# A recurrence with attention woven between its steps: new order of the preparation, new slots in the loop

## The diff under test

In the preparation ScalarE does a pair's copies of the keys (`stacked`) and the next pair's squares before most of the exponentials of tile 0, which came first before; a pair's `kev` is between them. The first chunks of tile 0's attention are taken a pair or two earlier (`CHUNKS`), its queries in pair 1 and not 2, and the 14 products per pair that only occupied TensorE (`fill`) are gone. TensorE projects both tiles of the next pair ahead of the scores. On VectorE `scaled` follows the last subtraction of the keys. In the loop the constants put pieces into other slots, the probabilities have three buffers and not two, the store is cut into one add per slot, the turn and square of the attention's output stand ahead of `post`, and two of VectorE's chains are cut elsewhere.

```diff
-CHUNKS = {3: (0, 1), 4: (2, 3), 5: (4,), 6: (5,), 7: (6,)}
+CHUNKS = {2: (0,), 3: (1,), 4: (2, 3), 5: (4,), 6: (5,), 7: (6,)}
-O_TURN = [0, 1]
-O_SQUARE = 1
-HEADS = [2, 3, 6, 7, 8, 9, 10]
+O_TURN = (60, 62)
+O_SQUARE = 63
+HEADS = (2, 3, 4, 7, 8, 9, 10)
-LOG_GUESS = 29
+LOG_GUESS = (29, 30)
-XO = [68, 69]
+XO = (69, 70)
-STORE = [52, 8]
+STORE = (52, 53, 8, 9)
-UNIT_AT = (-3, -2, -1, 2, 3, 4, 5, 6, 8, 9, 10, 14, 15, 17, 18, 19, 21, 22, 24, 25, 27, 28, 29, 30, 32, 33, 34, 35,
-      36, 38, 48, 49)
-EXP_AT = (-2, 0, 1, 3, 4, 5, 6, 7, 9, 10, 12, 16, 17, 18, 20, 21, 22, 23, 26, 27, 28, 29, 30, 31, 33, 34, 35, 37, 38,
-      41, 50, 53)
-CHUNK_AT = (5, 5, 5, 6, 6, 6, 8, 8, 9, 9, 10, 10, 12, 12, 12, 13, 18, 19, 19, 19, 20, 20, 20, 21, 23, 23, 24, 24, 24,
-      25, 25, 25, 29, 29, 29, 30, 30, 31, 31, 32, 33, 33, 33, 34, 34, 34, 35, 35, 40, 40, 40, 41, 41, 41, 42, 42, 55,
-      55, 56, 56, 56, 57, 57, 57)
-FILL_1 = (2, 3, 4, 5, 10, 14, 15, 16, 20, 23, 24, 26, 27, 37, 46, 47, 48, 51, 52, 53, 54, 55, 56, 59, 63)
-EARLY_FILL = (4, 14, 25, 48)
+UNIT_AT = (-3, -1, 0, 1, 2, 3, 4, 5, 6, 8, 9, 10, 14, 15, 17, 18, 19, 21, 22, 24, 25, 27, 28, 29, 30, 31, 32, 33, 34,
+      35, 36, 38)
+EXP_AT = (-2, 0, 1, 2, 3, 4, 5, 6, 7, 9, 10, 12, 16, 17, 18, 20, 21, 22, 23, 26, 27, 28, 29, 30, 31, 32, 33, 34, 35,
+      37, 38, 41)
+CHUNK_AT = (4, 4, 4, 5, 5, 8, 8, 8, 9, 12, 12, 12, 13, 13, 15, 16, 16, 16, 19, 19, 19, 20, 21, 22, 22, 24, 25, 26, 26,
+      26, 26, 27, 28, 29, 29, 29, 32, 33, 33, 33, 34, 35, 36, 36, 36, 37, 37, 40, 40, 40, 41, 42, 43, 43, 43, 44, 47,
+      47, 48, 49, 52, 52, 52, 53)
+FILL_1 = (2, 3, 5, 6, 12, 13, 15, 16, 18, 19, 20, 22, 23, 26, 27, 36, 46, 47, 48, 51, 52, 53, 54, 55, 58, 59, 63)
+EARLY_FILL = (25,)
...
# ScalarE, prepare(m, left)
-                chunks = CHUNKS.get(m, ())
-                for kc in chunks:
-                    first_exp(kc, 0)
-                    first_exp(kc, 1)
-                    if left and kc == chunks[0]:
-                        sums(m + 1)
-                    first_exp(kc, 2)
-                    first_exp(kc, 3)
...
+                stacked(m, 0, 0)
+                if left:
                     sums(m + 1)
+                stacked(m, 1, 0)
+                stacked(m, 0, 1)
+                if left == 2:
+                    normal(m + 2, 0)
+                stacked(m, 1, 1)
+                if left == 2:
+                    normal(m + 2, 1)
...
+                ks = [(kc, u) for kc in CHUNKS.get(m, ()) for u in range(4)]
                 for e in range(2):
+                    if left:
+                        squares(m + 1, e)
+                    if ks:
+                        first_exp(*ks[e])
...
+                kev(m, 0)
...
+                for kc, u in ks[2:]:
+                    first_exp(kc, u)
...
-                        wait(act, s["pv_pe"], 8 * i + gb - 1)
-                    a.activation(probs[:, gb % 2, j, :], s_bank[u % 2][:, :], ACT.Exp).then_inc(s["p_a"], 1)
+                        wait(act, s["pv_pe"], 8 * i + gb - 2)
+                    a.activation(probs[(8 * i + gb) % 3][:, j, :], s_bank[u % 2][:, :], ACT.Exp).then_inc(s["p_a"], 1)
...
# VectorE, prepare(m, left)
                 for e in range(2):
-                    if left:
-                        scaled(m + 1, e)
                     dve.wait_ge(s["k1_a"], 2 * m + e + 1)
...
                     dve.wait_ge(s["k2_a"], 2 * m + e + 1)
                     v.tensor_tensor(stack[e][:, :, 5, :], rest[e][:].rearrange("p (h d) -> p h d", h=H),
                                     stack[e][:, :, 3, :], ALU.subtract).then_inc(s["k3_v"], 1)
+                    if left:
+                        scaled(m + 1, e)
...
# TensorE, prepare(m, left)
                 if m:
-                    stacks(m - 1, 1)
-                chunks = CHUNKS.get(m, ())
-                for kc in chunks:
-                    first_chunk(kc, between if kc == chunks[0] else lambda part: None)
-                if not chunks:
-                    between(0)
-                    between(1)
+                    for half in range(2):
+                        stacks(m - 1, 1, half)
+                if left:
+                    norms(m + 1)
+                    for e in range(2):
+                        project(m + 1, e)
+                ks = [(kc, u) for kc in CHUNKS.get(m, ()) for u in range(4)]
+                for k in ks[0:2]:
+                    first_scores(*k)
+                for half in range(2):
+                    stacks(m, 0, half)
+                    if left == 2:
+                        turns(m + 2, half)
...
-                if left:
-                    pe.wait_ge(s["ss2_a"], m + 2)
-                    for _ in range(PREP_FILL):
-                        fill(t_bank, 0, 4, True)
-                if left == 2 and m > 0:
-                    turns(m + 2)
-                stacks(m, 0)
...
+                for n, k in enumerate(ks):
+                    first_outputs(*k)
+                    if n + 2 < len(ks):
+                        first_scores(*ks[n + 2])
```

More of the change, by code:

```diff
@@ L90, in parts @@
         post(n + 2, t + LEAD - TOK)
-Q1 = [-12, -11]
+Q1 = (-12, -11)
 QR = -10
@@ L97 @@
 Q3 = -8
-QT = [-6, -5]
-QE = [-5, -4]
-QE_V = [-4, -3]
+QT = (-6, -5)
+QE = (-5, -4)
+QE_V = (-4, -3)
 O_COPY = 58
-O_TURN = [0, 1]
-O_SQUARE = 1
-HEADS = [2, 3, 6, 7, 8, 9, 10]
+O_TURN = (60, 62)
+O_SQUARE = 63
+HEADS = (2, 3, 4, 7, 8, 9, 10)
 Z_TURN = 11
 Z_COPY = 11
-WO = [12, 13]
+WO = (12, 13)
 X_SQUARE = 13
@@ L117 @@
 BN = 26
-LOG_GUESS = 29
+LOG_GUESS = (29, 30)
 LOG_TANH = 30
-LOG_FIX = [31, 32]
+LOG_FIX = (31, 32)
 NORM = 36
-T2 = [37, 38]
+T2 = (37, 38)
 T2_TURN = 39
@@ L125 @@
 T2_COPY = 39
[L126 to L131, removed]
+F1 = (40, 41, 42, 43, 44, 45, 46, 47)
+Y1 = (44, 48)
+Y1_SQUARE = (45, 49)
+Y1_TURN = (45, 48, 48, 48, 49, 49, 50, 51)
+Y1_COPY = (48, 51)
+F2 = (50, 51, 52, 53, 54, 55, 56, 57)
 Y2 = 58
@@ L137 @@
 MOB2_TANH = 65
-XO = [68, 69]
+XO = (69, 70)
 XO_TURN = 71
 XO_COPY = 71
-Q_PE = [20, 23]
+Q_PE = (20, 23)
 Q_BIAS = 24
@@ L145 @@
 Q_FACTOR = 36
-Q_SCALE = [41, 42]
+Q_SCALE = (41, 42)
 G_HEADS = 8
@@ L269, in build @@
             DC * 2 * D, 2 * D, 2 * D, 4 * D, 2 * D, D, D, 2 * D, D, 3 * D)
-        y1st = sb("y1st", [P, 4 * D])
+        spare_buf = sb("spare_buf", [P, 8 * D])
+        y1st = spare_buf[:, 0:4 * D]
+        probs = tuple(buf.rearrange("p (j n) -> p j n", j=QUAD)
+                      for buf in (xp_buf[:, 0:8 * D], xp_buf[:, 8 * D:16 * D], spare_buf[:]))
         wkv = wkv.rearrange("p (c n) -> p c n", c=DC)
@@ L273, in build @@
         t1sq = t1sq.rearrange("p (e c t) -> p e c t", e=2, c=DC)
-        y = tuple(buf.rearrange("p (e n) -> p e n", e=2) for buf in (y0, y1st[:]))
+        y = tuple(buf.rearrange("p (e n) -> p e n", e=2) for buf in (y0, y1st))
         bns = y[0][:, 0, 0:6 * TILES].rearrange("p (i n) -> p i n", n=6)
@@ L627, in logs, with normal @@
                 a.activation(scal[:, 6, o:o + n], scal[:, 5, o:o + n], ACT.Tanh).then_inc(s["st_a"], 1)
-            def normal(m):
-                if m == 2:
+            def normal(m, e):
+                if m == 2 and e == 0:
                     act.wait_ge(s["st_g"], 4)
[L633 to L637, removed]
+                i = 2 * m + e
+                wait(act, s["t1_pe"], i - 1)
+                a.activation(xn[:, e, :], x_all[:, i, :], ACT.Identity, bias=beta_all[:, i:i + 1],
+                             scale=alpha_all[:, i:i + 1]).then_inc(s["xn_a"], 1)
             def modulated(m):
@@ L688, in first_exp, with stacked @@
                 a.activation(probs0[:, u % 2, :], s_bank[u % 2][:, :], ACT.Exp).then_inc(s["p_a"], 1)
+            def stacked(m, e, part):
+                src, a0, a1, ready, done = ((kf, 0, 3, "f_v", "k1_a"), (rest, 3, 5, "r1_v", "k2_a"))[part]
+                act.wait_ge(s[ready], 2 * m + e + 1)
+                if part == 0:
+                    wait(act, s["kst_pe"], 4 * m + 2 * e - 2)
+                v_h = src[e][:].rearrange("p (h o d) -> p h o d", h=H, o=1)
+                a.activation(stack[e][:, :, a0:a1, :], v_h.broadcast_to([P, H, a1 - a0, HD]), ACT.Copy)\
+                    .then_inc(s[done], 1)
             def prepare(m, left):
@@ L714, in prepare @@
                 for e in range(2):
[L715 to L719, removed]
-                    att(0, Q2)
[L721 to L725, removed]
@@ L726, in prepare @@
-                if left:
[L727 to L731, removed]
+                    if left:
+                        squares(m + 1, e)
+                    if ks:
+                        first_exp(*ks[e])
+                if m == 1:
+                    att(0, Q2)
+                kev(m, 0)
+                if m == 1:
                     for at in QE:
                         att(0, at)
-                kev(m, 0)
+                for kc, u in ks[2:]:
+                    first_exp(kc, u)
@@ L741, in _ @@
             norms(0)
-            normal(1)
+            for e in range(2):
```

(149 more changed lines are left out.)

32 lines of the change are left out of this document (11 added, 21 removed).

## What the kernel has to compute

```python
# x (2, 1024, 256), cond (2, 256); H = 16 heads of 16, FF = 1024
# block 1: a transformer layer in hyperbolic space
xm = expmap0(layer_norm(logmap0(x)) * (1 + sc_msa) + sh_msa)
q, k, v = (to_heads(plin(xm, w, b)) for w, b in ...)         # plin(x) = expmap0(logmap0(x) @ w + b)
attn = softmax(einsum('bhqd,bhkd->bhqk', logmap0(q), logmap0(k)) / sqrt(HD))
out_h = expmap0(einsum('bhqk,bhkd->bhqd', attn, logmap0(v)))
x1 = mobius_add(x, expmap0(g_msa * logmap0(plin(from_heads(out_h), w_o, b_o))))
xm = expmap0(layer_norm(logmap0(x1)) * (1 + sc_mlp) + sh_mlp)
ff = plin(plin(xm, w_f1, b_f1), w_f2, b_f2)
x = x + mobius_add(x1, expmap0(g_mlp * logmap0(ff)))
# block 2: a recurrence over the 1024 positions
for t in range(1024):
    h = tanh(x[:, t] @ Wx + b + h @ Wh)
    hs[:, t] = h
return x + hs
```

## The kernel as it stood

| | us |
|---|---|
| median of 3 runs (lowest, highest) | 1335.07 (1334.02, 1347.42) |
| the profiled execution: time, span | 1334.03, 1332.1 |
| first tanh of the recurrence begins at | 240.4 |
| TensorE matmul busy in the span | 1147.2 |
| VectorE, ScalarE, GpSimd busy | 622.1, 664.8, 402.6 |
| granted TensorE clock, mean; 80 to 100 us; 160 to 180 us | 0.955; 0.83; 0.51 |
| four projection products (L1305) at 84.16 us, at 88.88 us | 3.62, 1.80 |
| one step of the recurrence near 1300 us, with nothing beside it but clock products | 1.01 |

### Its profile

How to read it: one execution, slowest core, us unless ns; L and a number is a source line. 1 busy time by engine, 2 the same in 40 slices (tenths; PEclk the granted TensorE clock), 3 DMA queues, 4 the chain that set the end, 5 groups by cost and what they waited for, 6 DMA issues and landing times.

```text
span 1332.1 us, 76946 instructions
## 1 busy us (share of the span) xinstructions
PE 1147.2 (86%) x35149; PEld 755.9 (57%) x35149; DVE 622.1 (47%) x2423; ACT 664.8 (50%) x2211; POOL 402.6 (30%) x1104
## 2 busy tenths in 40 slices
PE   5888787899998898989898988898988888977787
PEld 3455465656565656566656665656565656643333
DVE  5765623445454445454545454545454545343332
ACT  2566665555555555555555554555555545422211
POOL 4622124323333333332323232333333332222100
PEclk9888868999999999999999999999999999985999
DMA  6200000000000000000000000000000000000000
GB/s 179 80 1 1 2 6 3 12 6 15 6 15 6 15 6 15 5 15 4 17 4 16 4 16 4 16 4 17 4 16 4 16 4 10 10 9 8 5 9 6
DMA packets 16186, 19.79 MB, mean 15 GB/s; under 512 B 3570, under 2 KB 14962, under 8 KB 15860
## 3 DMA queue, kind: packets, MB, share of 16 engines
q1 hardware_dynamic: 13824, 12.59, 3.3%
q10 hardware_dynamic: 2036, 2.27, 0.6%
HBM read 10.66 MB, written 2.10 MB: 10 GB/s over the span
## 4 chain that ended last, share of the span: by engine, by line
PE 60%; DVE 16%; ACT 11%; issue 7%; POOL 4%; DMA 0%; ACTq 0%; DVEq 0%; POOLq 0%
PE bank L1532 28%; DVE bank L1204 10%; PE bank L1443 7%; PE bank L1421 7%; PE bank L1459 7%; ACT hist L862 7%; PE bank L1305 2%; PE bank L1274 2%; DVE work L1213 1%; PE bank L1286 1%; PE bank L1280 1%; PE bank L1521 1%; POOL scal L425 1%; PE bank L1548 1%; ACT xp_buf L782 1%
## 5 line engine op out<-in xcount | busy, mean ns | idle before, releaser
L1532 PE MATMUL bank<-wh,hist 128*16 128x64 f32 x16384 | 440.8, 225 | 119.4 <-ACT hist L862 101.5
L1204 DVE STREAM_TRANSPOSE bank<-bank 128x64 f32<-128x64 f32 x1024 | 271.3, 265 | 564.6 <-PE bank L1532 560.9
L1532 PEld LDWEIGHTS bank<-wh,hist 128*16 128x16 f32 x16384 | 260.1, 97 | 341.3 <-ACT hist L862 317.5
L862 ACT ACTIVATE hist<-bank 128x4 f32<-128x4 f32 x1024 | 178.3, 174 | 551.2 <-DVE bank L1204 548.8
L782 ACT ACTIVATE xp_buf<-bank 128x512 f32<-128x512 f32 x480 | 283.5, 593 | 7.2 <-PE bank L1459 7.1
L1459 PE MATMUL bank<-qT,kT 96*128 96x64 bf16 x3840 | 199.2, 196 | 11.2 <-ACT xp_buf L782 3.8
L1443 PE MATMUL bank<-xp_buf,vals 128*17 128x64 f32 x7680 | 196.8, 223 | 8.7 <-issue 4.9
L1459 PEld LDWEIGHTS bank<-qT,kT 96*128 96x128 bf16 x3840 | 142.0, 99 | 71.4 <-ACT xp_buf L782 21.2
L1421 PE MATMUL bank<-wf,work 128*32 128x256 f32 x2048 | 160.6, 386 | 0.5 <-issue 0.5
L1443 PEld LDWEIGHTS bank<-xp_buf,vals 128*17 128x17 f32 x7680 | 141.7, 99 | 17.0 <-issue 10.6
L1286 PE MATMUL bank<-ident_bf 128*128 128x128 bf16 (+3 forms) x617 | 144.9, 281 | 0.0
(11 more groups left out here) (226 smaller groups left out, 1230.5 us busy)
## 6 DMA issues: line engine op xcount, KB each, us to landing
wf<-in_L_cond_w_f_dram SPq DMA_DIRECT2D x2, 1024.0 KB, 6.2
work<-in_x_dram SPq DMA_DIRECT2D x32, 64.0 KB, 2.2
work<-work SPq DMA_DIRECT2D x16, 128.0 KB, 2.1
out_dram<-work SPq DMA_DIRECT2D x64, 32.0 KB, 1.6
xp_buf<-in_x_dram SPq DMA_DIRECT2D x2, 768.0 KB, 16.2
wf<-in_L_cond_w_ada_dram ACTq DMA_DIRECT2D x2, 512.0 KB
xp_buf<-in_x_dram SPq DMA_DIRECT2D x2, 256.0 KB, 4.0
wf<-in_L_cond_w_ada_dram ACTq DMA_DIRECT2D x2, 256.0 KB
```

The source lines that it names most:

```text
L862: a.activation(hist[:, :, ROWS * (t + 1):ROWS * (t + 1) + B], z[:, 64:128].rearrange("p (c r) -> p c r", c=2)[:, :, B * m:B * m + B], ACT. ...
L1204: v.transpose(z[:, 64:128], z[:, 0:64]).then_inc(s["tr_v"], 1)
L1532: mm = t_.matmul(z[32 * j:32 * j + ROWS, 0:64], hist[:, c, base:base + ROWS], wh[:, c, 64 * j:64 * j + 64], start=False, stop=(c == 1 and ...
```

## A guess before measuring

The prediction took the recurrence's 1024 serial steps, 1.01 us each when quiet, as untouched by the change. From 1335 us it took 11 for the loop and 13 for the preparation: 1311 us, range 1293 to 1327.

## On the chip

Change in run time: -4.2%.

The kernel takes 1283.05 us (median of 4 runs, 1278.29 to 1285.81) against 1337.45 of the kernel before (4 runs, 1334.02 to 1347.42; the table of before has the median of three of them): a ratio of 0.9578, interval 0.9517 to 0.9639. The forecast was 1311 us.

A forecast was written before the change was run, and what follows sets the result against it.

The forecast's parts named there:

- the 14 to 17 us a pair: Preparation: with exponentials behind the key chain a pair takes 14 to 17 us, as ScalarE still needs each; 13 us gained.
- the clock products that leave: Preparation: products of 3.1 us leave, but a projection takes 3.62 us at half clock, 1.80 at full; nothing booked for both.
- the way to a slower kernel: Half clock adds some 7 us to each of seven pairs, fuller slots 0.3 us a tile: about 1352 us; slower chance 0.08.
- The residual's slot: Loop, VectorE: residual waits 0.89 us for GpSimd's factor, next transpose 0.54 us too late; one slot later the factor is there.
- The store's 0.18 us: Loop, VectorE: a store's two adds hold the engine 0.86 us and cost 0.18 a tile; split, each fits.
- The heads' 0.17 us: Loop, VectorE: the heads' chain cost some 0.17 us a tile, counted among the 0.9 us a tile to gain.
- crowded slots: Loop, TensorE: new slots of scores and output chunks leave about as many crowded as before; net gain 0.7 us a tile.
- 11 us for the whole loop: Loop: a net gain of 0.7 us a tile over 15 tiles, 11 us.

## Review

### Why the time fell twice as far as forecast

**The main cause is the order in the preparation, which the prediction sized at less than half.** It expected a pair of tiles to take 14 to 17 us with tile 0's exponentials behind the key chain, because ScalarE still has to do each of them, and counted 13 us in all. A pair takes 10.8 us with one chunk's four exponentials in it, and the preparation ended 30.1 us earlier (ScalarE's last key copy into `kT` begins at 138.2 us instead of 168.3). Putting the exponentials, with their scores and outputs, back ahead of the key chain, with everything else as after, brought the last key copy back to 173.4 us and the kernel to 1316.3 us, 33.3 above the 1283.05 of the kernel after (two comparisons, in which the kernel before differs by 5 us). What failed is the size of that term, the 14 to 17 us a pair. ScalarE's own work is the floor of a pair, as the prediction assumed, but it was never added up: it is 10.48 us of the 10.8 after, and it was 10.24 us of the 17.1 that a pair with one chunk took before. What went is delay on the key chain. Before, ScalarE's first copy of the keys began 5.5 to 10.2 us after its input was ready in each of four pairs, 30.9 us in sum; after, the same pairs have 2.9 us in one of them and nothing in the others. Of the 30.9 us ScalarE stood idle for 19.5, until TensorE had the scores for the exponential in front, and worked for 11.4, mostly on exponentials. So what the exponentials handed to the key chain was more their wait than their duration of about 0.6 us each. The scores and outputs moved on TensorE together with the exponentials on ScalarE, and no run parts the two.

**The clock let the products go, and is hardly a part of the gain.** The prediction booked nothing for the clock products that leave, and named as the way to a slower kernel that TensorE would fall to half clock without them, for 7 us in each of seven pairs. (That sum does not come out either: 49 us, and 4.5 in the loop, on top of 1311 are about 1365 and not 1352.) In the old order the fear was right in kind: with the products alone removed from the kernel before, the granted clock from 40 us to the last key copy fell from 0.89 to 0.74, the preparation grew by 4.8 us in all, and the kernel took 1335.67 us, 0.35% more than the kernel before in the same comparison. In the new order the clock is 0.91 without the products. With the exponentials first and everything else new, a pair took 17.4 us without the products and 15.7 with them, at full clock; in the new order, without them, it takes 10.8. So of these 6.7 us a pair the clock is 1.7 and the place of the exponentials 5.0, and with the products in and the exponentials first the last key copy came at 169.3 us, 31.1 later than in the kernel after. The kernel before had the products, so the 1.7 are no part of what it lost.

**The residual's slot was read rightly.** The prediction took from two rows that the residual came one slot too early for GpSimd's factor and cost 0.54 us a tile. With that slot moved in the kernel before, and one piece of the heads' chain to make room, its cost fell from 0.54 to 0.00 us in each tile and the kernel took 0.9940 of the time of the kernel before (0.9917 to 0.9963). The store's 0.18 us also went as forecast. The heads' 0.17 us did not: 0.15 are left, so that term was wrong.

**The slots of scores and chunks were taken as neutral, and are not.** The prediction counted crowded slots, found as many as before, and booked 11 us for the whole loop; it was 17.8. With the old slots and the old place of the turns in the kernel after, the loop took 1082.6 us against 1069.8, and the kernel 1297.83 us against 1283.05, no run of the one within the range of the other. Little of that stands in a slot of its own (1.7 us of medians over 13 tiles); most are single stalled steps. They are not held fast by the slots alone: five traces with the old slots have 17 to 29 us of them at full clock over 13 tiles, three with the new ones 12 to 19, so the two ranges overlap. The profile puts such waits on TensorE's instruction issue, and they go with the packets of the larger of the profile's two instruction queues (q8, 275 packets and 4.51 MB in the page of before). In the kernel after, 43 of the 44 steps that stall by over 0.15 us end at most 1.5 us ahead of the start of the next packet, where 35% of all steps do; the packets start 3.95 us apart. In the kernel before it is 39 of 49 steps, against 34%. That is a coincidence in time that no run moved, and why the new slots stall less is not shown. The gap in the slots matters too: with the turns moved and the old scores kept, the granted clock fell to 0.50 behind two nearly empty steps in a row. There were six such falls, five of them behind that place; they cost 8.4 us, and the kernel took 1304.8 us.

**The sum.** 30.1 us from the preparation, 17.8 from the loop, 0.2 from between. By the slots, the residual and the store are 0.71 us in each of 15 tiles, or 10.6 of the loop's 17.8, and the other 7 are the scattered stalls and the last tiles. By the runs, the residual's slot moved in the kernel before gave 5.1 us of loop, and the old slots put back in the kernel after cost 12.8. The two accounts do not agree closer, as one execution does not hold the stalls fast: two executions with the loop of the kernel after and another preparation took 1063.9 and 1071.5 us for it.

### What to carry to other kernels

Before moving an instruction off a chain, price the wait in front of it and not only its duration: in these traces an engine handed a wait to everything behind it in its order. Then add up the work of each engine in the stretch: the largest sum, here 10.48 us of a pair's 10.8, says how short it can get. A product that only keeps the clock paid in one order (4.8 us were lost without it), and another order held the clock without it, so test it again after a reordering and not by itself. Pieces that leave a slot should be replaced by others, since here empty slots cost the clock and crowded ones the step.

### What the runs showed of the hardware that was not expected

TensorE lost half its clock in the middle of a loop in which it was busy 92% of the time (73.64 of 80 us), a little over a microsecond after two steps that each held a product of the recurrence and one clock product; a step at half clock took up to 0.74 us longer. Without 14 products of 3.19 us in each pair, the preparation in its old order became longer by 4.8 us, though they did no work that anything needed. Most single stalled steps of the loop ended shortly ahead of a packet of an instruction queue (43 of 44 within 1.5 us in the kernel after, 39 of 49 in the kernel before, where about a third of all steps do). The same loop instructions took 1063.9, 1069.8 and 1071.5 us in three executions, with the difference in such steps, so a slot layout can't be judged to better than some 7 us from one trace.
